# Where the last twelve expert tiles are totalled, which engine adds epsilon, and when a tile is normalised

## The chip, the core and the metric

The kernel runs on one core of a Trainium2 chip. The core has a matrix engine (TensorE, PE in the profile), a vector engine (VectorE, DVE), an engine for activations (ScalarE, ACT), a general engine (GpSimd, POOL), a queue that only issues transfers (SyncE, SP), and 16 DMA engines that all queues share. Each engine works through its own list of instructions in order; between engines, order comes from semaphores alone. The metric is the device time of one execution in microseconds.

## The reference

One transformer layer on 2048 tokens (2 sequences of 1024) of width 128, in float32: causal attention with 16 heads, residual and LayerNorm, then a feed-forward part of which this is the core, and again residual and LayerNorm:

```python
probs = softmax(x @ Wr)                       # 8 classes; the last has no expert
p, ind = top_k(probs, 2)                      # only the first of the two is used
for j in range(7):
    acc = acc + _swiglu(x, Wu[j], Wg[j], Wd[j]) * (ind[..., 0:1] == j)
out = 2.0 * p[..., 0:1] * acc + _swiglu(x, Wu_s, Wg_s, Wd_s)
x = _layernorm(x + out)                       # (x - mean) / sqrt(var + 1e-5)
```

So each token goes to at most one of seven experts, and through a shared expert in any case.

## The kernel before

The kernel has four stages: `project`, `maxima`, `attend` and `experts`. The change lies in the last, in the part that starts at about 229 us.

Ahead of it, tokens are sorted by expert. GpSimd scatters the tokens' rows into a table in memory (`d.rows`), ordered by expert and padded to tiles of 128 rows that belong to one expert each; there is room for `ROUTED` = 22 tiles. The shared expert's result plus the residual (`sums`, the "base") is scattered likewise into `d.sums`, with the token's weight in a last column, and read back as `sum_in` in three portions (`SUM_PORTIONS`). Tokens that have no expert get their final row from the base alone: their rows are normalised by `base_rows` and stored by SP (`store_base`), a chunk of 512 tokens at a time. Chunks 0 and 1 of that are ScalarE's, chunks 2 and 3 (`ACT_BASE` on) VectorE's, in the steps that `BASE_STEPS` names.

Then the tiles. TensorE's loop (`step`, line 1195) is: transpose tile i+1 (`turn_tile`), gate and up products of tile i (`gate_up`), down product of tile i-1 (`down`), which writes 128x128 results into one bank of PSUM, `ps_y[:, 0, :]`. ScalarE copies the transposed tile, copies the next expert's weights and applies the SiLU. VectorE's loop (line 1481) is written out by hand. Its step i holds, in this order: `make_hidden(i + 1)`, the product of gate and up; `copy_y(i)`, which copies the tile's result from PSUM into one of eight buffers and so frees the bank for the next `down`; in two of the steps `base_rows`; and then, for each tile k that the list `FINISH[i]` names, the normalisation of tile k-1 and the statistics of tile k. `FINISH` spreads the 22 tiles evenly over the steps 5 to 21, so that tiles 0 and 1 come in step 5 and tile 21 in step 21.

`tile_statistics(k)` is four operations: the total (result times weight, plus base), `bn_stats`, `bn_aggr`, and the variance plus epsilon. GpSimd's `root` raises that to the power -0.5, VectorE's `normalise_tile` applies mean and root, and GpSimd's `give_back` returns the 128 rows to their tokens' places by an indirect DMA, where empty slots fall out of bounds. GpSimd's own list is root(0), the wait until all four base chunks are stored (a tile's rows overwrite base rows), and then root(i), give_back(i-1) for i from 1 to 21, and the last give_back. The total has two buffers, the normalised rows four.

Of the kernel before, what the change touches and what calls it, by code (L numbers as in the profile page):

```python
# [22 lines left out]
P = 128  # L23
# [5 lines left out]
N = B * T  # L29
# [24 lines left out]

SAFE_SCORE = 64.0
EARLY = NC_Q
Y_BUFS, OUT_BUFS = 8, 4
X_PORTIONS, SUM_PORTIONS = (0, 2, 8, 15, 22), (0, 4, 12, 22)
ACT_BASE, BASE_STEPS = 2, (1, 3)


FINISH_LAG = 5
FINISH = [[k for k in range(ROUTED)
           if FINISH_LAG + k * (ROUTED - 1 - FINISH_LAG) // (ROUTED - 1) == i] for i in range(ROUTED)]

# [830 lines left out]
def experts(nc, d, m, ctx):  # L898
# [9 lines left out]
    with ExitStack() as own:  # L908
# [6 lines left out]
        def sem(name):  # L915
# [9 lines left out]
        ps_proj = {EARLY: ps_wide[:, :], EARLY + 1: ps_h[:, :]}  # L925
        ps_rank = ps_h[:, 0:NT * E_ALL].rearrange("p (t e) -> p t e", t=NT)
        ps_tot = ps_wide[:, 0:E_ALL]
        attT, late_xT = sb("attT", [P, 2, QC]), sb("xT", [P, CHUNKS - EARLY, QC])
        xT = [m.xT[:, n, :] for n in range(EARLY)] + [late_xT[:, n, :] for n in range(CHUNKS - EARLY)]
        gate, shared_hT = sb("gate", [P, 2, QC]), sb("shared_hT", [P, 2, KB, QC])  # L930
        tileT = sb("tileT", [P, 2, P])
        hT = sb("hT", [P, 2, HID])
        w_now = m.v[:, :, :].rearrange("p n c -> p (n c)").rearrange("p (two h n) -> p two h n", two=2, h=2)
        y_sb = sb("y", [P, Y_BUFS, C])
        sums = sb("sums", [P, NT, C + 1])

        was_parts = m.parts[:, :, :, :].rearrange("p i s t -> p (i s t)")
        x_in, sum_in = (was_parts[:, k * ROUTED * (C + 1):(k + 1) * ROUTED * (C + 1)]
                        .rearrange("p (t c) -> p t c", c=C + 1) for k in range(2))
        total, normal = sb("total", [P, 2, C]), sb("normal", [P, OUT_BUFS, C])  # L940
        tile_bn, tile_stats = sb("tile_bn", [P, ROUTED, 6]), sb("tile_stats", [P, ROUTED, 2])
        tile_var, tile_rstd = sb("tile_var", [P, ROUTED]), sb("tile_rstd", [P, ROUTED])
        slot_e, onehot = sb("slot_e", shape), sb("onehot", shape, BF16)
# [25 lines left out]
        weighted, sums_scattered, base_stored = sem("weighted"), sem("sums_scattered"), sem("base_stored")  # L969
        base_var, base_scaled = sem("base_var"), sem("base_scaled")  # L970
        base_normed = [sem(f"base_normed{n}") for n in range(CHUNKS)]
        totalled, tile_var_ready, tile_rooted = sem("totalled"), sem("tile_var"), sem("tile_rooted")
        tile_normed = sem("tile_normed")
        turned, tile_copied, gate_ready, up_ready = (sem("turned"), sem("tile_copied"), sem("gate_ready"),
                                                     sem("up_ready"))
        gated, hidden_ready, w_copied = sem("gated"), sem("hidden_ready"), sem("w_copied")
        down_ready, y_copied = sem("down_ready"), sem("y_copied")

        with nc.Block() as block:  # L979
            @block.sync  # L980
# [30 lines left out]
            @block.gpsimd  # L1011
            def _(pool):

                for n in range(EARLY, CHUNKS):
                    row_scales(pool, m, n, var_ready, n - EARLY + 1, scaled)

                pool.wait_ge(ctx.rows_filled, ctx.ROWS_FILLED)
                pool.wait_ge(slots_ready, 1)
                for t in range(NT):
                    pool.indirect_dma_start(  # L1020
                        out=d.rows[:, :], out_offset=bass.IndirectOffsetOnAxis(ap=slot_to[:, t:t + 1], axis=0),
                        in_=m.rows[:, t, :], in_offset=None).then_inc(scattered, 16)

                def base_scales(n):

                    chunk = slice(n * TPC, (n + 1) * TPC)
                    pool.wait_ge(base_var, n + 1)
                    pool.tensor_tensor(m.rstd[:, chunk], m.var[:, chunk], m.half[:, :], ALU.pow)\  # L1028
                        .then_inc(base_scaled, 1)
                    pool.wait_ge(base_scaled, 2 * n + 1)  # L1030
                    pool.tensor_tensor(m.centre[:, chunk], m.centre[:, chunk], m.rstd[:, chunk], ALU.mult)\
                        .then_inc(base_scaled, 1)

                def scatter_sums(n):

                    pool.wait_ge(summed, n + 1)
                    if n == 0:
                        pool.wait_ge(weighted, 1)
                        pool.wait_ge(ctx.sums_filled, 2 * 16)
                    for t in range(n * TPC, (n + 1) * TPC):  # L1040
                        pool.indirect_dma_start(
                            out=d.sums[:, :], out_offset=bass.IndirectOffsetOnAxis(ap=slot_to[:, t:t + 1], axis=0),
                            in_=sums[:, t, :], in_offset=None).then_inc(sums_scattered, 16)

                def root(i):
                    pool.wait_ge(tile_var_ready, i + 1)
                    pool.tensor_tensor(tile_rstd[:, i:i + 1], tile_var[:, i:i + 1], m.half[:, 0:1], ALU.pow)\  # L1047
                        .then_inc(tile_rooted, 1)

                def give_back(i):  # L1050
                    pool.wait_ge(tile_normed, i + 1)
                    pool.indirect_dma_start(  # L1052
                        out=d.out_rows,
                        out_offset=bass.IndirectOffsetOnAxis(ap=ids_to[:, i:i + 1], axis=0),
                        in_=normal[:, i % OUT_BUFS, :], in_offset=None,
                        bounds_check=N - 1, oob_is_err=False).then_inc(returned[i % OUT_BUFS], 16)

                base_scales(0)
                base_scales(1)
                scatter_sums(0)  # L1060
                scatter_sums(1)
                base_scales(2)
                scatter_sums(2)
                scatter_sums(3)
                base_scales(3)
                pool.wait_ge(ids_loaded, 16)
                pool.tensor_copy(ids_to[:, :], ids[:, :]).then_inc(ids_ready, 1)
                pool.wait_ge(ids_ready, 1)
                root(0)
                pool.wait_ge(base_stored, 16 * CHUNKS)  # L1070
                for i in range(1, ROUTED):
                    root(i)
                    give_back(i - 1)
                give_back(ROUTED - 1)

            @block.tensor
            def _(pe):
# [107 lines left out]

                def down(i, par):
                    pe.wait_ge(hidden_ready, i + 3)
                    pe.wait_ge(y_copied, i + 1)
                    for k in range(KB):
                        mm = pe.matmul(ps_y[:, 0, :], hT[:, par, k * P:(k + 1) * P],  # L1190
                                       m.w_d[:, expert_of(e_before), k, :].rearrange("p e n -> p (e n)"),
                                       start=k == 0, stop=k == KB - 1)
                    mm.then_inc(down_ready, 1)
# [107 lines left out]
            def _(dve):  # L1301
# [135 lines left out]

                def copy_y(i):
                    dve.wait_ge(down_ready, i + 1)
                    if i >= Y_BUFS:  # L1440
                        dve.wait_ge(totalled, i - Y_BUFS + 1)
                    dve.tensor_copy(y_sb[:, i % Y_BUFS, :], ps_y[:, 0, :]).then_inc(y_copied, 1)  # L1442

                def tile_statistics(i):

                    if i in SUM_PORTIONS:
                        dve.wait_ge(sum_loaded[SUM_PORTIONS.index(i)], 16)
                    dve.wait_ge(y_copied, i + 2)
                    dve.scalar_tensor_tensor(total[:, i % 2, :], y_sb[:, i % Y_BUFS, :],
                                             sum_in[:, i, C:C + 1], sum_in[:, i, 0:C],  # L1450
                                             ALU.mult, ALU.add).then_inc(totalled, 1)
                    dve.wait_ge(totalled, i + 1)
                    dve.bn_stats(tile_bn[:, i, :], total[:, i % 2, :]).then_inc(dve_step, 1)
                    dve.wait_ge(dve_step, step())
                    dve.bn_aggr(tile_stats[:, i, :], tile_bn[:, i, :]).then_inc(dve_step, 1)
                    dve.wait_ge(dve_step, step())
                    dve.tensor_scalar(tile_var[:, i:i + 1], tile_stats[:, i, 1:2], EPS, None, ALU.add)\  # L1457
                        .then_inc(tile_var_ready, 1)

                def normalise_tile(i):  # L1460
                    dve.wait_ge(tile_rooted, i + 1)
                    if i >= OUT_BUFS:
                        dve.wait_ge(returned[i % OUT_BUFS], 16 * (i // OUT_BUFS))
                    dve.tensor_scalar(normal[:, i % OUT_BUFS, :], total[:, i % 2, :], tile_stats[:, i, 0:1],
                                      tile_rstd[:, i:i + 1], ALU.subtract, ALU.mult).then_inc(tile_normed, 1)

                make_hidden(0, 0)
                add_shared(CHUNKS - 1)
                dve.wait_ge(summed, CHUNKS)
                dve.nop().then_inc(y_copied, 1)  # L1470
                base_statistics(CHUNKS - 1)

                def base_rows(n):
# [7 lines left out]
                for i in range(ROUTED):  # L1481
                    if i + 1 < ROUTED:
                        make_hidden(i + 1, (i + 1) % 2)
                    copy_y(i)
                    if i in BASE_STEPS:
                        base_rows(ACT_BASE + BASE_STEPS.index(i))
                    for k in FINISH[i]:
                        if k >= 1:
                            normalise_tile(k - 1)
                        tile_statistics(k)  # L1490
                normalise_tile(ROUTED - 1)


# [108 lines left out]
```

## Time and profile before

| what | us |
|---|---|
| median of 3 runs | 311.61 (310.95 to 312.09) |
| the profiled execution's own time | 310.32 |
| span of its trace | 308.1 |
| TensorE busy | 263.9 |
| ScalarE busy | 200.4 |
| GpSimd busy | 160.9 |
| VectorE busy | 130.9 |

All times in the trace count from the span's start; 2.2 us of the profiled execution lie outside the span. Busy time is an average over four stages that are limited by different things. A line of the trace names the engine, the line of the program, the operation, and the output and inputs by their names; what stands in brackets is how long the engine was idle before it and what released it.

### The profile page before, as it was taken

What the parts mean: (1) busy time and instruction counts of PE and PEld (TensorE: products, weight loads), DVE (VectorE), ACT (ScalarE), POOL (GpSimd) and SP (SyncE); (2) the same over time, 40 slices, a digit from 0 to 9 for tenths busy, and PEclk for the clock granted to TensorE, in tenths of its full rate; (3) what the DMA queues carried; (4) which work ended last, traced back from release to release, by engine and by line L of the source; (5) the groups of instructions that cost most, each with busy time, mean ns of one, the idle gap of its engine ahead of it and who ended that gap; (6) DMA issues with size and microseconds to landing.
All of it is one profiled execution on the core that took longest, in us unless ns stands there. A gap on an engine that the chain in (4) does not pass through costs nothing. (4 is left out here: it accounts for less than half of the span.)

```text
span 308.1 us, 6072 instructions
## 1 busy us (share of the span) xinstructions
PE 263.9 (86%) x2176; PEld 155.1 (50%) x2176; DVE 130.9 (42%) x389; ACT 200.4 (65%) x257; POOL 160.9 (52%) x279
## 2 busy tenths in 40 slices
PE   4999268888989799899889879999979998999960
PEld 2355112333223245323233246766749997999950
DVE  0799500202011035343011147555254456888880
ACT  2021089999999998999999924521284665656610
POOL 5888432425262575544261503057778724777773
PEclk9999859999999999999999999999999999999996
DMA  4699987735849899404000000011177173010000
GB/s 139 195 378 371 316 297 294 244 133 164 245 110 209 62 244 34 139 0 138 3 0 2 0 2 0 2 34 51 51 124 216 53 192 93 21 33 23 26 6 0
DMA packets 37807, 35.81 MB, mean 116 GB/s; under 512 B 11173, under 2 KB 27432, under 8 KB 37779
## 3 DMA queue, kind: packets, MB, share of 16 engines
q1 hardware_dynamic: 36050, 32.38, 39.4%
q0 software_dynamic: 1728, 3.05, 3.0%
q8 instruction: 18, 0.29, 0.5%
q14 instruction: 11, 0.08, 0.1%
HBM read 20.03 MB, written 15.90 MB: 117 GB/s over the span
## 5 line engine op out<-in xcount | busy, mean ns | idle before, releaser
L759 ACT ACTIVATE p_sb<-ps_s 128x1024 f32<-128x1024 f32 x144 | 133.9, 1051 | 8.8 <-PE ps_s L686 8.2
L802 POOL TENSOR_SCALAR_AFFINE_SELECT p_sb<-p_sb 128x256 f32<-128x256 f32 x128 | 49.7, 407 | 78.2 <-ACT p_sb L759 75.8
L662 PE MATMUL ps_pv<-p_sb,v_st 128*32 128x512 f32 (+3 forms) x768 | 78.1, 502 | 0.6 <-POOL p_sb L802 0.5
L686 PE MATMUL ps_s<-qT,kT 32*128 32x512 f32 (+3 forms) x384 | 37.8, 424 | 19.4 <-ACT p_sb L759 16.5
L686 PEld LDWEIGHTS ps_s<-qT,kT 32*128 32x128 f32 x384 | 17.2, 188 | 66.6 <-ACT p_sb L759 53.7
L819 DVE COPY o_sb<-ps_pv 128x512 f32<-128x512 f32 x16 | 11.0, 690 | 66.5 <-PE ps_pv L662 66.5
L662 PEld LDWEIGHTS ps_pv<-p_sb,v_st 128*32 128x32 f32 x768 | 17.9, 109 | 25.6 <-issue 20.7
L1277 ACT ACTIVATE v<-w_ug 128x1024 f32 x22 | 23.2, 1056 | 5.3 <-issue 5.3
L1190 PE MATMUL ps_y<-w_d,ex_hT 128*128 x176 | 24.0, 280 | 2.7 <-DVE ex_y L1442 2.4
L1052 POOL DMA_INDIRECT out<-ex_normal,ex_ids_to x22 | 23.1, 1050 | 4.4 <-issue 4.4
L1232 ACT ACTIVATE ex_gate<-ps_g 128x512 f32<-128x512 f32 x16 | 9.5, 593 | 24.4 <-PE ps_g L1098 24.4
L1020 POOL DMA_INDIRECT expert_in<-rows,ex_slot_to x16 | 15.6, 973 | 16.9 <-DVE ex_slot_to L1402 12.3
L1190 PEld LDWEIGHTS ps_y<-w_d,ex_hT 128*128 128x128 f32 x176 | 21.4, 192 | 4.0 <-issue 4.0
L1181 PE MATMUL ps_g<-ex_tileT,v 128*128 128x128 f32 x176 | 23.3, 276 | 0.0
L1181 PE MATMUL ps_u<-ex_tileT,v 128*128 128x128 f32 x176 | 23.3, 275 | 0.0
L1181 PEld LDWEIGHTS ps_u<-ex_tileT,v 128*128 128x128 f32 x176 | 21.4, 192 | 0.0
L1181 PEld LDWEIGHTS ps_g<-ex_tileT,v 128*128 128x128 f32 x176 | 21.4, 192 | 0.0
L1047 POOL TENSOR_TENSOR ex_tile_rstd<-ex_tile_var,half 128x1 f32<-128x1 f32 x22 | 12.4, 565 | 15.3 <-DVE ex_tile_var L1457 11.4
L1322 DVE TENSOR_TENSOR ex_shared_hT<-ps_u,ex_gate 128x512 f32<-128x512 f32 x16 | 11.0, 690 | 21.8 <-PE ps_u L1100 18.9
L825 DVE RECIPROCAL inv<-ps_pv 128x16 f32<-128x16 f32 x16 | 4.1, 258 | 37.2 <-PE ps_pv L672 37.2
L1263 ACT ACTIVATE ex_tileT<-ps_xe 128x128 f32<-128x128 f32 x22 | 6.1, 275 | 20.8 <-PE ps_xe L1172 20.8
L1435 DVE TENSOR_TENSOR ex_hT<-ps_u,ex_gate 128x512 f32<-128x512 f32 x22 | 15.2, 691 | 7.3 <-ACT ex_gate L1267 6.2
(163 smaller groups left out, 363.7 us busy)
## 6 DMA issues: line engine op xcount, KB each, us to landing
qT<-q_parts SPq DMA_DIRECT2D x8, 512.0 KB, 4.4
kT<-k_parts SPq DMA_DIRECT2D x8, 512.0 KB, 6.0
q_parts<-parts SPq DMA_DIRECT2D x4, 512.0 KB, 5.3
k_parts<-parts SPq DMA_DIRECT2D x4, 512.0 KB, 6.3
w_ug<-in_L_ffn_Wu SPq DMA_DIRECT2D x1, 1792.0 KB, 10.9
w_ug<-in_L_ffn_Wg SPq DMA_DIRECT2D x1, 1792.0 KB, 10.7
expert_in<-zeros SPq DMA_DIRECT2D x1, 1408.0 KB, 15.0
sums<-zeros SPq DMA_DIRECT2D x1, 1408.0 KB, 14.8
```

The source lines that it names most:

```text
L662: mm = pe.matmul(ps_pv[q % 2][h * VW:(h + 1) * VW, q0:QC], m.v_st[b][:, kt, h, :], p_sb[:, slot, h, at:at + width], start=j in CHUNK_START ...
L686: mm = pe.matmul(ps_s[i % S_BUFS][:, h % 2, at:at + width], m.kT[b][rows, kt * P:(kt + 1) * P], m.qT[b][rows, c * QC + q0:(c + 1) * QC], s ...
L759: act.activation(p_sb[:, (it * GROUPS + j) % P_SLOTS, 2 * pair:2 * pair + 2, :], ps_s[i % S_BUFS][:, :, :], ACT.Exp, scale=SCALE)\
L802: pool.affine_select(out=heads[:, :, a:a + P], in_=heads[:, :, a:a + P], compare_op=ALU.is_ge, fill=0.0, base=0, pattern=[[0, 2], [1, P]], ...
L819: dve.tensor_copy(o_sb[:, :], ps_pv[q % 2][:, :]).then_inc(evacuated, 1)
L1020: pool.indirect_dma_start(out=d.rows[:, :], out_offset=bass.IndirectOffsetOnAxis(ap=slot_to[:, t:t + 1], axis=0), in_=m.rows[:, t, :], in_ ...
L1047: pool.tensor_tensor(tile_rstd[:, i:i + 1], tile_var[:, i:i + 1], m.half[:, 0:1], ALU.pow)\
L1052: pool.indirect_dma_start(out=d.out_rows, out_offset=bass.IndirectOffsetOnAxis(ap=ids_to[:, i:i + 1], axis=0), in_=normal[:, i % OUT_BUFS, ...
L1181: mm = pe.matmul(bank[par][:, k * P:(k + 1) * P], w_now[:, par, half, k * P:(k + 1) * P], tileT[:, par, :], start=True, stop=True)
L1190: mm = pe.matmul(ps_y[:, 0, :], hT[:, par, k * P:(k + 1) * P], m.w_d[:, expert_of(e_before), k, :].rearrange("p e n -> p (e n)"), start=k ...
L1277: act.activation(w_now[:, par, :, :], m.w_ug[:, of, :, :].rearrange("p e h n -> p (e h) n"), ACT.Copy).then_inc(w_copied, 1)
L1435: dve.tensor_tensor(hT[:, par, :], ps_u[par][:, :], gate[:, par, :], ALU.mult)\
```

## The change

Three things at once. The results of tiles 0 to 9 are still copied into SBUF, each into a buffer of its own, but those of tiles 10 to 21 are totalled straight from PSUM; for that `down` writes alternately into `ps_y` and into `ps_h`, and waits, from tile 12 on, for the total of two tiles before. The addition of epsilon moves from VectorE to GpSimd, ahead of the root. And VectorE's loop, for each tile of its list, first makes that tile's statistics and then normalises the one before it in the list. The list itself is new: nothing before step 8, tile 0 in step 8, tiles 1 and 2 in step 9, then each tile from 10 on in its own step with one of the older tiles beside it in seven of those steps (`ORDER` is the sequence that results). The totals get four buffers. `base_rows` of chunk 3 moves from step 3 to step 6.

```diff
-ACT_BASE, BASE_STEPS = 2, (1, 3)
-FINISH_LAG = 5
-FINISH = [[k for k in range(ROUTED)
-           if FINISH_LAG + k * (ROUTED - 1 - FINISH_LAG) // (ROUTED - 1) == i] for i in range(ROUTED)]
+ACT_BASE, BASE_STEPS = 2, (1, 6)
+DIRECT, TOTALS = 10, 4
+BACKLOG = {8: (0,), 9: (1, 2), 10: (3,), 11: (4,), 13: (5,), 14: (6,), 16: (7,), 17: (8,), 19: (9,)}
+FINISH = [list(BACKLOG.get(i, ())) + ([i] if i >= DIRECT else []) for i in range(ROUTED)]
+ORDER = [k for tiles in FINISH for k in tiles]
...
+        tile_y = (ps_y[:, 0, :], ps_h[:, 0:C])
...
-                def root(i):
-                    pool.wait_ge(tile_var_ready, i + 1)
+                def root(n):
+                    i = ORDER[n]
+                    pool.wait_ge(tile_measured, n + 1)
+                    pool.tensor_scalar(tile_var[:, i:i + 1], tile_stats[:, i, 1:2], EPS, None, ALU.add)\
+                        .then_inc(tile_shielded, 1)
+                    pool.wait_ge(tile_shielded, n + 1)
                     pool.tensor_tensor(tile_rstd[:, i:i + 1], tile_var[:, i:i + 1], m.half[:, 0:1], ALU.pow)\
                         .then_inc(tile_rooted, 1)
...
                 def down(i, par):
                     pe.wait_ge(hidden_ready, i + 3)
-                    pe.wait_ge(y_copied, i + 1)
+                    if i - 2 < DIRECT:
+                        pe.wait_ge(y_taken, max(i, 1))
+                    else:
+                        pe.wait_ge(totalled, ORDER.index(i - 2) + 1)
                     for k in range(KB):
-                        mm = pe.matmul(ps_y[:, 0, :], hT[:, par, k * P:(k + 1) * P],
+                        mm = pe.matmul(tile_y[i % 2], hT[:, par, k * P:(k + 1) * P],
...
+                    if i < DIRECT:
+                        dve.wait_ge(y_taken, i + 2)
+                        y = y_sb[:, i, :]
+                    else:
+                        dve.wait_ge(down_ready, i + 1)
+                        y = tile_y[i % 2]
+                    if n >= TOTALS:
+                        dve.wait_ge(tile_normed, n - TOTALS + 1)
+                    dve.scalar_tensor_tensor(total[:, n % TOTALS, :], y, sum_in[:, i, C:C + 1],
+                                             sum_in[:, i, 0:C], ALU.mult, ALU.add).then_inc(totalled, 1)
...
-                    copy_y(i)
+                    if i < DIRECT:
+                        copy_y(i)
                     if i in BASE_STEPS:
                         base_rows(ACT_BASE + BASE_STEPS.index(i))
                     for k in FINISH[i]:
-                        if k >= 1:
-                            normalise_tile(k - 1)
-                        tile_statistics(k)
+                        n = ORDER.index(k)
+                        tile_statistics(n)
+                        if n >= 1:
+                            normalise_tile(n - 1)
```

GpSimd's list keeps its order, now by place n in `ORDER`: root(0), the wait for the stored base, then root(n), give_back(n-1).

## Rows read from the trace of the kernel before

**Rows 1.** The page: busy time by engine, and the chain that ended last.

```profile
PE 263.9 (86%) x2176; PEld 155.1 (50%) x2176; DVE 130.9 (42%) x389; ACT 200.4 (65%) x257; POOL 160.9 (52%) x279
...
POOL out L1052 7%; POOL expert_in L1020 5%; POOL ex_tile_rstd L1047 4%; PE ps_g L1181 2%; PE ps_u L1181 2%; PE ps_y L1190 2%; PE ps_g L1098 1%; PE ps_y L1109 1%; PE ps_u L1100 1%; ACT x L1252 1%; PE ps_log L1124 1%; ACT rows L893 1%; POOLq L979 1%; POOL rstd L1028 0%; POOL rstd L883 0%
```

**Rows 2.** GpSimd's timeline (start, duration in us), first and last of 21 pairs.

```profile
257.29 0.55 POOL L1047 TENSOR_TENSOR ex_tile_rstd<-ex_tile_var,half 128x1 f32<-128x1 f32 x1 [3.86 <-DMA out<-x]
258.07 1.07 POOL L1052 DMA_INDIRECT out<-ex_normal,ex_ids_to  x1 [0.23 <-issue]
259.31 0.57 POOL L1047 TENSOR_TENSOR ex_tile_rstd<-ex_tile_var,half 128x1 f32<-128x1 f32 x1 [0.16 <-DVE ex_tile_var L1457]
...
261.41 0.57 POOL L1047 TENSOR_TENSOR ex_tile_rstd<-ex_tile_var,half 128x1 f32<-128x1 f32 x1 [0.31 <-DVE ex_tile_var L1457]
...
301.05 1.09 POOL L1052 DMA_INDIRECT out<-ex_normal,ex_ids_to  x1 [0.20 <-issue]
302.45 0.97 POOL L1052 DMA_INDIRECT out<-ex_normal,ex_ids_to  x1 [0.30 <-issue]
```

**Rows 3.** Busy time, 257.3 to 298.3: PE, PEld, DVE, ACT, POOL.

```profile
257.30:298.30 41.00, 38.38 (x330) 37.10 (x328) 34.37 (x123) 22.31 (x37) 30.72 (x39) 1.00 0.07 24
```

**Rows 4.** Groups of instructions, 222 to 308.1: busy us, mean ns.

```profile
L1052 POOL DMA_INDIRECT out<-ex_normal,ex_ids_to x22 | 23.1, 1050 | 4.4 <-issue 4.4
...
L1435 DVE TENSOR_TENSOR ex_hT<-ps_u,ex_gate 128x512 f32<-128x512 f32 x22 | 15.2, 691 | 7.3 <-ACT ex_gate L1267 6.2 <-PE ps_u L1181 1.1
...
L1047 POOL TENSOR_TENSOR ex_tile_rstd<-ex_tile_var,half 128x1 f32<-128x1 f32 x22 | 12.4, 565 | 15.3 <-DVE ex_tile_var L1457 11.4 <-DMA out<-x 3.9
L1464 DVE TENSOR_SCALAR ex_normal<-ex_total,ex_tile_stats,ex_tile_rstd 128x128 f32<-128x128 f32 x22 | 7.9, 360 | 6.7 <-POOL ex_tile_rstd L1047 6.7
...
L1442 DVE COPY ex_y<-ps_y 128x128 f32<-128x128 f32 x22 | 6.2, 282 | 0.5 <-PE ps_y L1190 0.4
...
L1457 DVE TENSOR_SCALAR ex_tile_var<-ex_tile_stats 128x1 f32<-128x1 f32 x22 | 3.4, 154 | 0.8
...
L1031 POOL TENSOR_TENSOR centre<-centre,rstd 128x4 f32<-128x4 f32 x4 | 0.8, 201 | 0.3
```

**Rows 5.** GpSimd's timeline: a return's like, a root, a dependent product.

```profile
221.35 0.96 POOL L1020 DMA_INDIRECT expert_in<-rows,ex_slot_to  x1 [0.30 <-issue]
222.33 1.05 POOL L1028 TENSOR_TENSOR rstd<-var,half 128x4 f32<-128x4 f32 x1
223.47 0.20 POOL L1031 TENSOR_TENSOR centre<-centre,rstd 128x4 f32<-128x4 f32 x1
```

**Rows 6.** TensorE's timeline: down products of tiles 0, 1, 20, 21.

```profile
236.07 1.06 PE L1190 MATMUL ps_y<-w_d,ex_hT 128*128 x8
...
238.86 1.06 PE L1190 MATMUL ps_y<-w_d,ex_hT 128*128 x8
...
295.53 1.06 PE L1190 MATMUL ps_y<-w_d,ex_hT 128*128 x8
297.17 1.15 PE L1190 MATMUL ps_y<-w_d,ex_hT 128*128 x8 [0.59 <-DVE ex_y L1442]
```

**Rows 7.** VectorE's timeline: chunk 3's base rows, then one tile.

```profile
248.09 1.12 DVE L1477 TENSOR_SCALAR x<-ex_sums,stats,rstd 128x128 f32<-128x128 f32 x4 [2.20 <-POOL centre L1031]
...
251.45 0.29 DVE L1442 COPY ex_y<-ps_y 128x128 f32<-128x128 f32 x1 [0.18 <-PE ps_y L1190]
251.66 0.34 DVE L1449 SCALAR_TENSOR_TENSOR ex_total<-ex_y,parts 128x128 f32<-128x128 f32 x1
252.04 0.29 DVE L1453 BATCH_NORM_STATS2 ex_tile_bn<-ex_total 128x6 f32<-128x128 f32 x1
252.37 0.18 DVE L1455 BATCH_NORM_AGGREGATE ex_tile_stats<-ex_tile_bn 128x2 f32<-128x6 f32 x1
```

**Rows 8.** Line 990, the base stores: from issue to landing, four transfers.

```profile
DMA to landing us min/median/max: 5.6/6.5/7.1
```

More of the change, by code:

```diff
@@ L56 @@
 EARLY = NC_Q
-Y_BUFS, OUT_BUFS = 8, 4
+OUT_BUFS = 4
 X_PORTIONS, SUM_PORTIONS = (0, 2, 8, 15, 22), (0, 4, 12, 22)
-ACT_BASE, BASE_STEPS = 2, (1, 3)
-FINISH_LAG = 5
-FINISH = [[k for k in range(ROUTED)
-           if FINISH_LAG + k * (ROUTED - 1 - FINISH_LAG) // (ROUTED - 1) == i] for i in range(ROUTED)]
+ACT_BASE, BASE_STEPS = 2, (1, 6)
[3 more added lines that the diff above has]
+ORDER = [k for tiles in FINISH for k in tiles]
 UNIT = [((1, 4),), ((1, 0),), ((1, 5), (1, 7)), ((1, 1),), ((1, 2),), ((1, 3),),
@@ L933, in experts @@
         w_now = m.v[:, :, :].rearrange("p n c -> p (n c)").rearrange("p (two h n) -> p two h n", two=2, h=2)
-        y_sb = sb("y", [P, Y_BUFS, C])
+        y_sb = sb("y", [P, DIRECT, C])
         sums = sb("sums", [P, NT, C + 1])
@@ L939, in experts @@
                         .rearrange("p (t c) -> p t c", c=C + 1) for k in range(2))
-        total, normal = sb("total", [P, 2, C]), sb("normal", [P, OUT_BUFS, C])
+        total, normal = sb("total", [P, TOTALS, C]), sb("normal", [P, OUT_BUFS, C])
         tile_bn, tile_stats = sb("tile_bn", [P, ROUTED, 6]), sb("tile_stats", [P, ROUTED, 2])
@@ L971, in experts @@
         base_normed = [sem(f"base_normed{n}") for n in range(CHUNKS)]
-        totalled, tile_var_ready, tile_rooted = sem("totalled"), sem("tile_var"), sem("tile_rooted")
+        totalled, tile_measured, tile_rooted = sem("totalled"), sem("tile_measured"), sem("tile_rooted")
+        tile_shielded = sem("tile_shielded")
         tile_normed = sem("tile_normed")
@@ L976, in experts @@
         gated, hidden_ready, w_copied = sem("gated"), sem("hidden_ready"), sem("w_copied")
-        down_ready, y_copied = sem("down_ready"), sem("y_copied")
+        down_ready, y_taken = sem("down_ready"), sem("y_taken")
         with nc.Block() as block:
@@ L1043, in scatter_sums, with give_back @@
                             in_=sums[:, t, :], in_offset=None).then_inc(sums_scattered, 16)
-                def root(i):
-                    pool.wait_ge(tile_var_ready, i + 1)
+                def root(n):
[4 more added lines that the diff above has]
+                    pool.wait_ge(tile_shielded, n + 1)
                     pool.tensor_tensor(tile_rstd[:, i:i + 1], tile_var[:, i:i + 1], m.half[:, 0:1], ALU.pow)\
                         .then_inc(tile_rooted, 1)
-                def give_back(i):
-                    pool.wait_ge(tile_normed, i + 1)
+                def give_back(n):
+                    i = ORDER[n]
+                    pool.wait_ge(tile_normed, n + 1)
                     pool.indirect_dma_start(
@@ L1054, in give_back @@
                         out_offset=bass.IndirectOffsetOnAxis(ap=ids_to[:, i:i + 1], axis=0),
-                        in_=normal[:, i % OUT_BUFS, :], in_offset=None,
-                        bounds_check=N - 1, oob_is_err=False).then_inc(returned[i % OUT_BUFS], 16)
+                        in_=normal[:, n % OUT_BUFS, :], in_offset=None,
+                        bounds_check=N - 1, oob_is_err=False).then_inc(returned[n % OUT_BUFS], 16)
                 base_scales(0)
@@ L1070, in _ @@
                 pool.wait_ge(base_stored, 16 * CHUNKS)
-                for i in range(1, ROUTED):
-                    root(i)
-                    give_back(i - 1)
+                for n in range(1, ROUTED):
+                    root(n)
+                    give_back(n - 1)
                 give_back(ROUTED - 1)
@@ L1439, in copy_y @@
                     dve.wait_ge(down_ready, i + 1)
[L1440 to L1453, printed above, removed]
-                    dve.wait_ge(dve_step, step())
[L1455 to L1464, printed above, removed]
+                    dve.tensor_copy(y_sb[:, i, :], tile_y[i % 2]).then_inc(y_taken, 1)
+                def tile_statistics(n):
+                    i = ORDER[n]
+                    portion = max(k for k in range(len(SUM_PORTIONS) - 1) if SUM_PORTIONS[k] <= i)
+                    dve.wait_ge(sum_loaded[portion], 16)
+                    if i < DIRECT:
[8 more added lines that the diff above has]
+                                             sum_in[:, i, 0:C], ALU.mult, ALU.add).then_inc(totalled, 1)
+                    dve.wait_ge(totalled, n + 1)
+                    dve.bn_stats(tile_bn[:, i, :], total[:, n % TOTALS, :]).then_inc(dve_step, 1)
+                    dve.wait_ge(dve_step, step())
+                    dve.bn_aggr(tile_stats[:, i, :], tile_bn[:, i, :]).then_inc(tile_measured, 1)
@@ L1465, in normalise_tile @@
+                def normalise_tile(n):
+                    i = ORDER[n]
+                    dve.wait_ge(tile_rooted, n + 1)
+                    if n >= OUT_BUFS:
+                        dve.wait_ge(returned[n % OUT_BUFS], 16 * (n // OUT_BUFS))
+                    dve.tensor_scalar(normal[:, n % OUT_BUFS, :], total[:, n % TOTALS, :], tile_stats[:, i, 0:1],
                                       tile_rstd[:, i:i + 1], ALU.subtract, ALU.mult).then_inc(tile_normed, 1)
@@ L1469, in _ @@
                 dve.wait_ge(summed, CHUNKS)
-                dve.nop().then_inc(y_copied, 1)
+                dve.nop().then_inc(y_taken, 1)
                 base_statistics(CHUNKS - 1)
```

## The prediction, made before the changed kernel was run

> **What bounds the kernel now.** I read the page first, then the last stretch engine by engine. The busy line makes TensorE look like the limit (86% of the span) and GpSimd like a bystander (52%), but that is an average over all stages [rows 1]. The chain that ended last is what sets the end, and it is led by GpSimd with 17%, of which 7% are the returns of finished tiles (the indirect DMAs of line 1052) and 4% the roots of line 1047 [rows 1]. So the second view is GpSimd's timeline over the expert tiles [rows 2]. The reader is to see one long train: the root of tile 1 starts at 257.29, released by the landing of the base rows' store, and from there root and return alternate until 302.14; one more return ends at 303.42, and the span ends 4.7 us later. The train holds 21 pairs of one root and one return, (302.14 - 257.29) / 21 = 2.136 us each. TensorE's last matmuls begin at 297.17 [rows 6], 6.2 us before the last return is issued.
>
> Is GpSimd the limit of the train, or does it wait in it? A pair holds 0.57 us of root, 0.20 of gap and about 1.05 of return [rows 2, 4]. Where the next operand is long ready, GpSimd goes from a return to the next operation in 0.02 us: an indirect DMA that starts at 221.35 and takes 0.96 is followed by a root at 222.33 [rows 5]; I reckon with 0.03. So a pair could take 0.57 + 0.20 + 1.05 + 0.03 = 1.85 us; the other 0.29 is waiting for VectorE, whose epsilon addition is named as the releaser of the roots [rows 2]. VectorE in turn is nearly full in this stretch (34.37 us of 41.00) and GpSimd has 30.72 [rows 3]. Two engines thus run in step, and neither has much room.
>
> **The change part by part.** The sum is a date, the end of the last return, and it has three terms: when the train starts, what a pair costs, and what follows.
>
> *The start.* Before, VectorE makes the first tile's statistics in its step 5; the new list has the first in step 8 (tile 0) and the next in step 9 (tiles 1 and 2). The train can't start before tile 1's statistics, since a return stands behind the next tile's root in GpSimd's program. Step 9 waits, ahead of them, for the copy of tile 9's result, and so for its last product. Products follow one another by 2.79 us (236.07 to 238.86) while nothing holds TensorE [rows 6]; tile 9's starts at 236.07 + 9 x 2.79 = 261.18 and lasts 1.06. Then by VectorE's own distances: copy 0.04 later, total 0.21 after that, 0.38 to the statistics, 0.33 to the aggregate, 0.18 for it [rows 7], and 0.10 until GpSimd starts. That is 263.48, against 257.29: **6.2 us later**.
>
> *The base rows moved* from step 3 to step 6 take their 1.12 us of VectorE with them, and with them chunk 3's store on the SP queue, which GpSimd awaits behind tile 0's root. Today VectorE stands 2.20 us ahead of them [rows 7]; that wait goes. In step 6 they follow the copy of tile 6 (product at 252.81, copy 253.9) and end about 255.3. The store's landing takes 5.6 to 7.1 us [rows 8], so the wait ends at 262.5 at the latest, a microsecond before tile 1's statistics. I cost it at nothing; the statistics of step 9 are its cover, and without them each microsecond of it would be one on the end. Behind it on SP stand only the final waits; the loads of the sums are issued before it and have a store less beside them.
>
> *The pair.* It gets one more operation, a 128x1 addition on GpSimd, and a wait for it ahead of the root. No row shows that addition. The nearest are the 128x4 products, 0.20 us each, which also follow a root by a wait on their own engine: 222.33 + 1.05 = 223.38, next at 223.47, so 0.09 [rows 4, 5]. I take 0.20 + 0.08, since their form (small operands, a simple operation) is the closest. From below it could be nothing, if the sequencer hides it in the 0.2 us ahead of the return; from above it is as dear as the root itself, 0.57 + 0.08. What VectorE then needs per pair is 0.89 us from the total to the aggregate's end and a normalisation of 0.36 [rows 4, 7], and per step one product of hidden rows, 0.69. A step with two tiles takes 3.2 us at most, and GpSimd's two pairs over 4; for a step with one, it is 1.94 against 2.13. So VectorE no longer holds GpSimd, and the wait of 0.29 goes: the normalisation stands behind the next statistics, when its root is done. The pair becomes 0.20 + 0.08 + 0.57 + 0.20 + 1.05 + 0.03 = **2.13 us**: what the better order saves, the added operation takes. 21 pairs cost 44.7 us against 44.85.
>
> The Trainium skill (GPSIMD Engine Reference, Engine selection) advises against this move: elementwise work is to go to VectorE rather than GpSimd. Here the rows bear it out for a tiny operand: VectorE's epsilon costs 0.15 us [rows 4] on an engine that the new order relieves, and GpSimd's substitute is estimated at 0.28 on the one that then sets the pace.
>
> *Copies and banks.* Twelve copies of 0.28 us leave VectorE [rows 4], and two banks let the product of one tile run while the other is read. TensorE's stops go: tile 20's product starts at 295.53 today, 3.7 us behind 236.07 + 20 x 2.79 = 291.87 [rows 6]. The total now reads PSUM; bound from both sides by the copy (0.28) and today's total (0.34) [rows 4, 7], and off the path in either case. The new waits of TensorE for the total of two tiles before stand behind VectorE, which is paced by GpSimd: 19 pairs from step 10 on, 19 x 2.13 = 40.5 us, against 12 steps of 2.79 = 33.5 us for TensorE. Those stops are covered by the train, and TensorE's gain isn't on the path. The four buffers of totals and of normalised rows are free several pairs ahead, and a return lands long before its buffer comes round.
>
> *The sum.* 263.48 + 21 x 2.13 - 0.03 + 1.28 (the last return with its gap, 302.14 to 303.42) = 309.4, against 303.42: **+6.0 us**. On the profiled execution's 310.32 us that is 316.3; that execution lies 1.3 us below the median of the runs, 311.61, and on the median it is 317.6.
>
> **The rivals.**
>
> (a) *Not slower: the addition costs nothing.* Place: the 0.2 us between root and return. The train ends no later than today when a pair takes (303.42 - 1.25 - 263.48) / 21 = 1.84 us, which is today's floor without any addition. For it: GpSimd's gaps ahead of each return are idle. Against: the dependent root must wait for the addition, and the 128x4 products show their 0.2 us in full [rows 5]. It gives 311.6 (pair 1.85: +0.1).
>
> (b) *Faster: TensorE leads.* If the end follows TensorE, the 3.7 us of its stops come off: 307.9. That asks GpSimd for 21 pairs in (303.42 - 3.7 - 1.25 - 263.48) / 21 = 1.67 us, less than root, gap and return take by themselves. TensorE's busy share in the stretch speaks for it, 38.38 of 41.00 us against GpSimd's 30.72 [rows 3]. The Trainium skill (Perfetto Trace Analysis, Identifying the Most-Contended Engine) says to pick the engine to optimise by occupancy, for TensorE by its weight loads; by that rule TensorE, with 37.10 us of loads, is the engine to relieve, and the change does so. The chain speaks against the rule here.
>
> (c) *Slower still: GpSimd goes on waiting in each pair.* The gap ahead of a root stays at the 0.31 of today [rows 2] or the addition costs as much as a root: a pair of 2.4 to 2.5, +11.7 to +13.8, so 323 to 325. For it: the two engines hand a result to and fro in every pair. Against: by the starts above tile n's statistics are ready about a microsecond before GpSimd wants them.
>
> **How the numbers follow.** A measurement can tell about 0.5%, 1.6 us, from no change. My forecast, a pair of 2.0 to 2.25 (+3.3 to +8.5), gets 0.74; (a), pairs up to 1.92, 0.10; (b) 0.05; (c) 0.11. Predicted 317.6. The range leaves out (b), (c) and the lower part of (a): from a pair of 1.93 (+1.8, 313.4) to one of 2.32 (+10.0, 321.6). Slower by over 0.5%: 0.74 + 0.11 and a little of (a), 0.86; within: 0.08; faster: 0.06.
>
> **What would show it.** GpSimd's timeline decides: the root of tile 1 near 263.5 (start right), 21 pairs at 2.13 with a gap near 0.03 after each return (pace right), the addition at 0.20 with 0.08 behind it. TensorE's products should run at 2.79 until about tile 11 and then stop for VectorE, and VectorE should wait for roots. The prediction is wrong if the first return comes before 260, or if a pair comes near 1.84.

## The result, and the profile after

| | median us | profiled execution | its span |
|---|---|---|---|
| kernel before | 311.28 | 310.32 | 308.1 |
| changed kernel | 319.88 | 319.45 | 317.6 |

The ratio is 1.0282, with an interval of 1.0247 to 1.0317: the change costs 8.6 us by the medians and 9.1 us between the two profiled executions. (The median before was 311.61 of three runs; a fourth brings it to 311.28.) The forecast was 317.6 us, slower, in a range of 313.4 to 321.6.

The page of the changed kernel, busy time by engine and two parts of the chain that ended last:

```profile
PE 263.9 (83%) x2176; PEld 154.9 (49%) x2176; DVE 125.5 (40%) x355; ACT 200.4 (63%) x257; POOL 168.4 (53%) x301
...
POOL 18%; PE 14%; issue 4%; ACT 2%; DVE 2%; POOLq 1%; ACTq 0%; DVEq 0%
POOL out L1060 7%; POOL expert_in L1023 5%; POOL ex_tile_rstd L1054 4%; PE ps_g L1189 3%; PE ps_u L1189 3%; POOL ex_tile_var L1051 2%; PE ps_y L1201 1%; PE ps_g L1106 1%; PE ps_y L1117 1%; PE ps_h L1201 1%; PE ps_u L1108 1%; ACT x L1263 1%; PE ps_log L1132 1%; POOLq L982 1%; ACT rows L894 1%
```

Against [rows 1], the returns and roots keep their 7% and 4%, and the added operation, `ex_tile_var`, appears in the chain with 2%. GpSimd is the only engine whose busy time rose, from 160.9 to 168.4 us; VectorE's fell by 5.4.

GpSimd's timeline in the changed kernel, from the conversion of the token numbers over the root of the first tile and the first two pairs to the last two returns (start, duration; in brackets the idle time before it and what ended it):

```profile
248.26 0.20 POOL L1075 CAST ex_ids_to<-ex_ids 128x22 uint32<-128x22 f32 x1
261.20 0.24 POOL L1051 TENSOR_SCALAR ex_tile_var<-ex_tile_stats 128x1 f32<-128x1 f32 x1 [12.73 <-DVE ex_tile_stats L1471]
261.52 0.58 POOL L1054 TENSOR_TENSOR ex_tile_rstd<-ex_tile_var,half 128x1 f32<-128x1 f32 x1
263.87 0.22 POOL L1051 TENSOR_SCALAR ex_tile_var<-ex_tile_stats 128x1 f32<-128x1 f32 x1 [1.77 <-DVE ex_tile_stats L1471]
264.17 0.58 POOL L1054 TENSOR_TENSOR ex_tile_rstd<-ex_tile_var,half 128x1 f32<-128x1 f32 x1
264.95 1.15 POOL L1060 DMA_INDIRECT out<-ex_normal,ex_ids_to  x1 [0.21 <-issue]
266.14 0.25 POOL L1051 TENSOR_SCALAR ex_tile_var<-ex_tile_stats 128x1 f32<-128x1 f32 x1
266.48 0.57 POOL L1054 TENSOR_TENSOR ex_tile_rstd<-ex_tile_var,half 128x1 f32<-128x1 f32 x1
267.24 1.15 POOL L1060 DMA_INDIRECT out<-ex_normal,ex_ids_to  x1 [0.19 <-issue]
...
310.49 1.15 POOL L1060 DMA_INDIRECT out<-ex_normal,ex_ids_to  x1 [0.19 <-issue]
311.94 0.97 POOL L1060 DMA_INDIRECT out<-ex_normal,ex_ids_to  x1 [0.30 <-issue]
```

This is to be read beside [rows 2]. The train starts at 263.87 and not at 257.29, and what released it is VectorE's statistics, no longer the store. Inside it, the gap after a return is 0.04 us (264.95 + 1.15 = 266.10, next at 266.14), where GpSimd used to wait for VectorE. A pair takes (311.64 - 263.87) / 21 = 2.275 us against 2.136. The last return ends at 312.91 against 303.42.

Who waits for whom has turned round. The changed kernel's list of waits over its last stretch (total us, times, longest):

```profile
DVE ex_normal L1478 <- POOL ex_tile_rstd L1054: 16.8, 20, 1.9
POOL ex_tile_var L1051 <- DVE ex_tile_stats L1471: 14.5, 2, 12.7
...
PE ps_h L1201 <- DVE ex_hT L1446: 7.0, 4, 3.0
```

VectorE now waits 16.8 us for roots (6.7 before, [rows 4]), GpSimd only twice, at the start, and TensorE waits for VectorE's hidden rows. Busy time over the train itself, 263.9 to 311.6, in the columns of [rows 3]:

```profile
263.90:311.60 47.70, 31.96 (x270) 30.47 (x268) 28.62 (x93) 17.84 (x30) 41.16 (x63) 0.94 0.06 20
```

GpSimd's 41.16 us, with 0.19 us ahead of each of the 21 returns, 0.08 ahead of each root and 0.04 after each return, make 47.6 of the 47.70 us: inside the train GpSimd waits for no other engine. So the granted clock of TensorE, 0.94 in this stretch against 1.00 before (the column behind the five engines), is not on the path.

### The profile page after: what moved, and what is told of

The parts are those of the page before. It is cut to its first block and busy times, and to the rows that moved or that the text cites. A ratio compares the mean times of both kernels' runs of the same rounds, so it can differ in the third digit from the quotient of the medians.

```text
span 317.6 us, 6065 instructions
## 1 busy us (share of the span) xinstructions
PE 263.9 (83%) x2176; PEld 154.9 (49%) x2176; DVE 125.5 (40%) x355; ACT 200.4 (63%) x257; POOL 168.4 (53%) x301
## 5 line engine op out<-in xcount | busy, mean ns | idle before, releaser
L760 ACT ACTIVATE p_sb<-ps_s 128x1024 f32<-128x1024 f32 x144 | 134.0, 1051 | 8.8 <-PE ps_s L687 8.2
L1060 POOL DMA_INDIRECT out<-ex_normal,ex_ids_to x22 | 25.1, 1142 | 4.4 <-issue 4.4
L1044 POOL DMA_INDIRECT sums<-ex_sums,ex_slot_to x16 | 15.5, 969 | 5.0 <-issue 5.0
L1201 PE MATMUL ps_h<-w_d,ex_hT 128*128 x88 | 12.0, 280 | 7.0 <-DVE ex_hT L1446 7.0
L1117 PEld LDWEIGHTS ps_y<-w_d,ex_shared_hT 128*128 128x128 f32 x128 | 14.8, 192 | 1.0 <-DVE ex_shared_hT L1333 0.5
```

The lines of the kernel that those rows point to most:

```text
L760: act.activation(p_sb[:, (it * GROUPS + j) % P_SLOTS, 2 * pair:2 * pair + 2, :], ps_s[i % S_BUFS][:, :, :], ACT.Exp, scale=SCALE)\
L1044: pool.indirect_dma_start(out=d.sums[:, :], out_offset=bass.IndirectOffsetOnAxis(ap=slot_to[:, t:t + 1], axis=0), in_=sums[:, t, :], in_of ...
L1060: pool.indirect_dma_start(out=d.out_rows, out_offset=bass.IndirectOffsetOnAxis(ap=ids_to[:, i:i + 1], axis=0), in_=normal[:, n % OUT_BUFS, ...
L1117: mm = pe.matmul(ps_y[:, t, :], shared_hT[:, n % 2, k, t * P:(t + 1) * P], m.w_d[:, SHARED, k, :], start=k == 0, stop=k == KB - 1)
L1201: mm = pe.matmul(tile_y[i % 2], hT[:, par, k * P:(k + 1) * P], m.w_d[:, expert_of(e_before), k, :].rearrange("p e n -> p (e n)"), start=k ...
```

## The experiments

Profiled executions reach the expert tiles at dates up to 3 us apart, though the programs don't differ ahead of them: the conversion of the token numbers starts at 247.99 in the kernel before, at 248.26 in the changed one, at 248.2 to 251.1 in those below. The date goes with the clock granted to TensorE much earlier. In every run the clock falls between 32 and 36 us, where TensorE is busy for 0.2 to 2.4 us, after 3.6 or more from 28 to 32; it stands at 0.50 (the lower of its levels, 1.2 and 2.4 GHz) from 36 to 40 us and is back at 1.00 by 52. Its mean from 30 to 60 us is 0.83 in the three runs with the conversion at 248.0 to 248.3, 0.77 in the five at 249.6 to 250.4, and 0.72 in the two at 250.8 and 251.1. So the table counts from that conversion: to the start of the train, and to the end of the last return. Each ratio is to the kernel before as it ran beside that kernel (medians 311.28 for the changed kernel, 311.95 for the next four rows, 312.38 for the last four). The row of the kernel before, from GpSimd's timeline:

```profile
247.99 0.20 POOL L1067 CAST ex_ids_to<-ex_ids 128x22 uint32<-128x22 f32 x1
```

| kernel | to start | pair | to last return | against before | ratio to before (interval) |
|---|---|---|---|---|---|
| before | 9.30 | 2.136 | 55.43 | | |
| changed | 15.61 | 2.275 | 64.65 | +9.22 | 1.0282 (1.0247 to 1.0317) |
| changed, epsilon on VectorE | 15.77 | 1.840 | 55.67 | +0.24 | 1.0015 (0.9992 to 1.0038) |
| changed, base rows in step 3 | 15.63 | 2.276 | 64.70 | +9.27 | 1.0316 (1.0285 to 1.0347) |
| that, and the list from step 5 | 8.75 | 2.276 | 57.83 | +2.40 | 1.0106 (1.0061 to 1.0151) |
| that, and epsilon on VectorE | 8.67 | 1.966 | 51.24 | -4.19 | 0.9878 (0.9837 to 0.9919) |
| changed, epsilon added twice | 15.60 | 2.566 | 70.75 | +15.32 | one run, 325.4 us |
| changed, addition in the root's form | 15.58 | 2.167 | 62.37 | +6.94 | 1.0193 (1.0143 to 1.0242) |
| before, epsilon on GpSimd | 9.43 | 2.276 | 58.50 | +3.07 | 1.0076 (1.0039 to 1.0114) |
| before, normalised behind | 9.07 | 2.010 | 52.55 | -2.88 | 0.9903 (0.9868 to 0.9939) |

**Epsilon on VectorE again, in the changed kernel.** Theory 1 is that of the prediction: the start of the train and GpSimd's own work set the end. The addition goes from GpSimd's `root` into VectorE's `tile_statistics`.

```diff
-                    pool.wait_ge(tile_measured, n + 1)
-                    pool.tensor_scalar(tile_var[:, i:i + 1], tile_stats[:, i, 1:2], EPS, None, ALU.add)\
...
+                    dve.wait_ge(tile_measured, n + 1)
+                    dve.tensor_scalar(tile_var[:, i:i + 1], tile_stats[:, i, 1:2], EPS, None, ALU.add)\
```

> The changed kernel with epsilon added on VectorE again, all else kept. Theory 1 (the train of roots and returns on GpSimd sets the end, and GpSimd is busy throughout): the train starts 0.2 us later, near 264.1, and a pair loses the addition with its gap, 0.33 us: 1.94 if the return keeps its 1.15 us, 1.84 if the return falls back to 1.05. The last return ends at 264.1 + 21 x 1.94 + 1.25 = 306.1 (or 304.0), so 313 (or 311) us of time against 319.9. Theory 2 (the pair is long because GpSimd and VectorE wait for one another): the operation only changes engines, the pair stays near 2.2, and the time at 318 to 320. Theory 3 (the train starts late because the base rows' store moved to step 6): says nothing of the pair, and the start stays.

GpSimd's timeline in this run:

```profile
267.83 0.60 POOL L1051 TENSOR_TENSOR ex_tile_rstd<-ex_tile_var,half 128x1 f32<-128x1 f32 x1
268.62 1.03 POOL L1057 DMA_INDIRECT out<-ex_normal,ex_ids_to  x1 [0.20 <-issue]
269.69 0.58 POOL L1051 TENSOR_TENSOR ex_tile_rstd<-ex_tile_var,half 128x1 f32<-128x1 f32 x1
270.45 1.04 POOL L1057 DMA_INDIRECT out<-ex_normal,ex_ids_to  x1 [0.18 <-issue]
```

The pair falls to 1.840 us and the return to 1.03: the branch of theory 1 in which the return becomes shorter too. Theory 2 falls: the operation did not merely change engines. So on GpSimd the addition costs 2.275 - 1.840 = 0.435 us per pair, 21 x 0.435 = 9.1 us in all. What is left of the change, a start 6.5 us later and a pair 0.296 shorter (21 x 0.296 = 6.2), comes out even: 312.44 us against 311.95 in the same runs.

**Base rows back in step 3**, `ACT_BASE, BASE_STEPS = 2, (1, 3)`.

> The changed kernel with the base rows of chunk 3 back in VectorE's step 3. Theory 1 (the start is set by step 9's statistics of tile 1): the store lands near 257, nobody waits for it, the train starts at 263.9 as before this edit, and the time stays within 0.5 us of 319.9. Theory 3 (the store's landing sets the start): the train starts 4 to 5 us earlier and the time falls to about 315.

The train starts 15.63 us after the conversion, as in the changed kernel (15.61), released by VectorE's statistics as there, and the last return is 0.05 us apart:

```profile
265.20 0.22 POOL L1051 TENSOR_SCALAR ex_tile_var<-ex_tile_stats 128x1 f32<-128x1 f32 x1 [1.80 <-DVE ex_tile_stats L1471]
```

Theory 3 falls. The median, 321.17, is 1.3 us above that of the changed kernel, where at most 0.5 was expected; in the profiled executions the conversion itself came 1.3 us later here (249.57 against 248.26), so there the difference lies ahead of the train.

**The list from step 5**, with the base rows in step 3.

```diff
-BACKLOG = {8: (0,), 9: (1, 2), 10: (3,), 11: (4,), 13: (5,), 14: (6,), 16: (7,), 17: (8,), 19: (9,)}
+BACKLOG = {5: (0,), 6: (1,), 7: (2,), 8: (3,), 9: (4, 5), 11: (6,), 13: (7,), 15: (8,), 17: (9,)}
```

> The changed kernel with the base rows back in step 3 and a list that begins in step 5 (tiles 0, 1, 2, 3 in steps 5 to 8, 4 and 5 in step 9, 6 to 9 in steps 11, 13, 15, 17; tiles 10 to 21 in their own steps as before). Theory 1: the train starts at 257.3, when the store has landed, and keeps its pair of 2.28 us, so the last return ends at 257.3 + 21 x 2.28 + 1.25 = 306.3, 6.6 us earlier than in the changed kernel: 313.3 us, still 2 us above the kernel before. Theory 2: with one tile in most steps VectorE paces GpSimd by TensorE's 2.79 us, and the time stays at 317 to 320.

GpSimd's timeline, the start of the train:

```profile
258.64 0.22 POOL L1051 TENSOR_SCALAR ex_tile_var<-ex_tile_stats 128x1 f32<-128x1 f32 x1 [3.38 <-DMA out<-x]
```

The landing of the store releases the train now, 6.9 us earlier than in the changed kernel, and the last return ends 6.8 us earlier, with the pair at 2.276 as in the run above. Theory 2, a pace set by TensorE, falls. The start is a term of its own and goes one to one into the end.

**Both together.**

> Both edits: epsilon on VectorE, base rows in step 3, the list that begins in step 5. Theory 1: the start of 257.3 and the pair of 1.94 add up to a last return at 257.3 + 21 x 1.94 + 1.25 = 299.3; the last tile's product is an equal bound, 5.1 us from its end to the last return's, which gives about 300. So 3 to 4 us less than the kernel before: 307.5 to 308.5 us. Theory 2: no better than the kernel before, 311 to 313 us.

Counted from the conversion, the last return ends 4.19 us earlier than in the kernel before; the median is 308.29 us and the ratio 0.9878: this version beats both. Its chain that ended last, at the end of the tiles (date, us):

```profile
292.92 0.89 PE ps_g L1186 x8
293.81 0.89 PE ps_u L1186 x8
294.70 0.91 PE ps_y L1198 x8
295.61 0.04 DVEq L1462
295.64 0.04 issue
295.69 0.36 DVE ex_total L1463
```

TensorE's down products follow one another by 2.79 us from the second to the twentieth tile, 2.82 at most. TensorE sets the end now, as the chain shows, and the pair of 1.966 holds waits of GpSimd again. How much of this is owed to the two banks and how much to the later normalisation, this run can't tell; the last run below bears on it.

**Epsilon added twice**, to price the operation alone.

```diff
-                    pool.wait_ge(tile_shielded, n + 1)
+                    pool.wait_ge(tile_shielded, 2 * n + 1)
+                    pool.tensor_scalar(tile_var[:, i:i + 1], tile_stats[:, i, 1:2], EPS, None, ALU.add)\
+                        .then_inc(tile_shielded, 1)
+                    pool.wait_ge(tile_shielded, 2 * n + 2)
```

> The changed kernel with GpSimd's addition of epsilon made twice, one after the other, before each root (the second writes the same value). It prices the operation by itself. Theory 1: each pair of 2.28 us gets one more operation with its gap, 0.25 + 0.08, and becomes 2.61; 21 pairs add 6.9 us, about 327 us in all. If each operation that stands between two returns also lengthens the return (1.03 us with the root alone, 1.15 with an addition), the return becomes 1.25 to 1.27, the pair 2.72 and the time about 329. Theory 2 (the engines wait for one another): part of the operation is taken up by waiting, and the pair grows by less than 0.2.

Groups of GpSimd's instructions in this run (busy us, mean ns; line 1051 is the first addition, 1054 the second):

```profile
L1063 POOL DMA_INDIRECT out<-ex_normal,ex_ids_to x22 | 25.1, 1142 | 4.4 <-issue 4.4
L1057 POOL TENSOR_TENSOR ex_tile_rstd<-ex_tile_var,half 128x1 f32<-128x1 f32 x22 | 12.5, 569 | 1.8
L1051 POOL TENSOR_SCALAR ex_tile_var<-ex_tile_stats 128x1 f32<-128x1 f32 x22 | 5.4, 245 | 14.9 <-DVE ex_tile_stats L1474 14.2
L1054 POOL TENSOR_SCALAR ex_tile_var<-ex_tile_stats 128x1 f32<-128x1 f32 x22 | 4.6, 208 | 1.8
```

The pair grows by 0.29, not by 0.33 or more: the second addition takes 0.21 and its gap 0.08, and the return stays as it was (mean 1.142 in both kernels, the short last one included). All of it reaches the end, 21 x 0.29 = 6.1 us of the 70.75 - 64.65. That is against theory 2 again. The first addition behind a return takes 0.04 more than one behind another, and the second doesn't lengthen the return further.

**The addition in the root's form.**

```diff
-                    pool.tensor_scalar(tile_var[:, i:i + 1], tile_stats[:, i, 1:2], EPS, None, ALU.add)\
+                    pool.tensor_tensor(tile_var[:, i:i + 1], tile_stats[:, i, 1:2], eps_col[:, 0:1], ALU.add)\
...
```

> The changed kernel with the addition in another form: epsilon stands in a column of its own, filled once while GpSimd is idle, and a tensor-tensor addition takes the place of the addition of a constant, so that all arithmetic of the train has the root's form. If the longer return (1.15 against 1.03 us) comes with any added operation: addition 0.20, return 1.15, pair 2.22, about 318.7 us. If it comes with the other form of operation between returns: addition 0.20, return 1.03, pair 2.11, about 316.5 us.

Groups of GpSimd's instructions in this run:

```profile
L1061 POOL DMA_INDIRECT out<-ex_normal,ex_ids_to x22 | 23.9, 1088 | 4.4 <-issue 4.4
...
L1052 POOL TENSOR_TENSOR ex_tile_var<-ex_tile_stats,ex_eps_col 128x1 f32<-128x1 f32 x22 | 4.4, 201 | 15.0 <-DVE ex_tile_stats L1474 14.4
```

Neither branch: the addition takes its 0.20, but the return 1.09, half way between 1.03 and 1.15, and the pair 2.167 where 2.22 or 2.11 was expected. The median of 318.87 us meets the first branch's 318.7 by chance: in the profiled execution, 319.14 us, the conversion came 2 us later than in the changed kernel's. The form of the operation matters, and so does its presence. What lengthens the return stays open.

**The kernel before with epsilon on GpSimd alone.**

> The kernel before with one part of the change alone: epsilon is added on GpSimd. Start of the train as before, 257.3. Theory 1: the pair can't be shorter than GpSimd's own 2.28 us (it was 2.14 with waits), so 21 pairs cost at least 3 us more: 314.5 to 316.5 us. Theory 2 (what counts is the way to and fro, which gets shorter on VectorE by as much as it grows on GpSimd): within 1 us of the kernel before.

Pair 2.276, the same as in the changed kernel in spite of the old order, and 3.07 us more to the last return, as theory 1 has it: of the 21 x 0.435 = 9.1 us of the addition, the waits of the old order take up the rest. With that much work per pair GpSimd has no wait left that another order could take away.

**The kernel before with the later normalisation alone** (the two lines of VectorE's loop exchanged, four buffers of totals).

> The kernel before with another part of the change alone: a tile is normalised behind the next one's statistics, with four buffers of totals. Theory 1: the waits of 0.29 us per pair go, GpSimd's own pair is 1.84 us, and the end comes by TensorE and the last tile instead of by the train: 2 to 4 us faster than the kernel before, 308 to 310 us. If VectorE, which still makes the copies and the addition, is as full as GpSimd, the waits stay and the time with them: 311 to 312 us.

A gain of 2.88 us to the last return, ratio 0.9903. The waits for the epsilon of VectorE, 11.4 us before with the first included [rows 4], are 2.2 us in all:

```profile
POOL ex_tile_rstd L1047 <- DMA out<-x: 3.6, 1, 3.6
...
POOL ex_tile_rstd L1047 <- DVE ex_tile_var L1459: 2.2, 3, 0.9
```

That stretch begins at 259, after the first tile's statistics, so the long first wait of 4.7 us isn't in it; the later waits were 6.7 us before. The pair is 2.010 and not the 1.84 of GpSimd's own work, because TensorE leads here already, with one bank and all copies in place. The profile page of this run, the chain that ended last by engine:

```profile
PE 26%; POOL 6%; issue 3%; DVE 2%; ACT 2%; POOLq 1%; ACTq 0%
```

TensorE's stops up to tile 20's product, over 20 x 2.79 = 55.8 us, are 0.9 us in this run, 3.7 before and none in the early list with epsilon on VectorE. So it is the order of VectorE's work that takes most of them away. The two banks and the missing copies alone were not tried; the early list that has them ends 1.3 us sooner (51.24 against 52.55), and that is all that they and the list can have added there.

## Why the prediction held, and where it was off

*The start* was put at 263.48, 6.2 us late. It came at 263.87, and measured from the conversion 15.61 - 9.30 = 6.3 us late. The statistics of step 9 released it, as the timeline shows, and the list alone (base rows in step 3 on both sides) moved it back.

*The base rows* were costed at nothing, and moving them back changed nothing (64.70 against 64.65). The bound on the landing was too long: 5.6 to 7.1 us was read from transfers that ran beside others [rows 8], and chunk 3's store, the last of the four, lands 2.8 us after its issue in the changed kernel. The cover was so much larger.

*The pair* is the term that was mis-sized: 2.13 forecast, 2.275 measured, so 21 x 0.145 = 3.0 us of the 9.2. It lies above the band of 2.0 to 2.25 that had most of the chance, and inside the range only because that went on to 2.32. The addition was 0.25 and not 0.20, and the return 1.15 and not 1.05. The estimate took the addition's price from a like operation and looked for it in the operation alone; it did not ask whether an operation ahead of a return changes the return, although the rows have 0.96 us for an indirect DMA right behind another [rows 5] and a mean of 1.05 behind a root [rows 4]. The gaps (0.08, 0.19, 0.04) and the root were right. The other half of that step, that VectorE's wait of 0.29 goes, held: without the addition the pair is 1.840, where 1.85 was worked out as the floor. The break-even of rival (a) is confirmed by the same run: with a pair of 1.84 the kernel is as fast as before, 1.0015. Its reason, an addition that costs nothing, is not: the idle 0.19 us ahead of each return stayed.

*The sum* thus reads +6.3 for the start and 21 x (2.275 - 2.136) = +2.9 for the pairs, 9.2 in all, where 6.0 was forecast, 6.2 for the start and -0.1 for the pairs.

*Rival (b)*, TensorE leading, was wrong for the changed kernel: TensorE's stops up to tile 20's product did not go but grew from 3.7 to 8.4 us, and moved to the products of tile 12 and later, 3.0 us at the longest (that of tile 21). TensorE does lead once the two other terms are undone, and the rival's price was right: 0.9878 of 311.61 is 307.8, where 307.9 was worked out. There the rule of the Trainium skill (Perfetto Trace Analysis, Identifying the Most-Contended Engine) points to the right engine: over the train TensorE has 37.34 us busy and 36.97 of weight loads out of 41.30, GpSimd 33.95. Over the train of the changed kernel it does so too, and names GpSimd, 41.16 against 31.96 and 30.47. In the kernel before it named TensorE where the chain named GpSimd; there one change of order, which leaves TensorE's work as it is, gave 2.9 us, by way of TensorE's stops. The advice of the Trainium skill (GPSIMD Engine Reference, Engine selection) to keep elementwise work on VectorE is borne out: the addition takes 0.25 us on GpSimd against 0.15 on VectorE, and with its gap and the longer return it costs 0.435 us per pair, where on VectorE, in the changed order, it was off the path. *Rival (c)*, waits that stay, falls: the gap after a return is 0.04.

*TensorE's copies and banks* off the path: held. The first product that waits is tile 12's:

```profile
270.46 1.15 PE L1201 MATMUL ps_y<-w_d,ex_hT 128*128 x8 [0.47 <-DVE ex_hT L1446]
```

The stops name VectorE's hidden rows, 9.9 us in all, and never the total of two tiles before. The prediction gave the end of TensorE's stops to the copies and banks; the run with the later normalisation alone shows that the order does most of it. One reading of the rows was off and changes nothing: in the kernel before, TensorE's last product starts 5.3 us ahead of the issue of the last return, 302.45, and 6.2 ahead of its end.

## What to carry to other kernels

When a chain of small operations on one engine sets the end, price a change by two numbers, when the chain can start and what one link costs, and ask of the engine with the greatest busy share only where it would take the lead. A wait that a better order removes can be spent only once: here its 6.2 us paid for two thirds of an operation moved onto the very engine that sets the pace, and the rest and the later start were left over. Of a change in three parts, try the parts, and in which kernel matters: the later normalisation was worth 2.9 us in the kernel before, until TensorE led; the addition cost 9.1 in the changed kernel, but 3.1 in the old order, where it took up waits; the late list cost 6.8.

## What the runs showed that was not expected

The time of an indirect DMA on GpSimd goes with what the engine did just before it. A scatter or a return right behind another takes 0.96 or 0.97 us [rows 2, 5]; a return behind a root alone takes 1.03 in most cases; behind a tensor-tensor addition and a root 1.09; behind an addition of a constant and a root 1.15, and a second addition of the same kind adds nothing (1.15 again). So the kind of the operations between two such DMAs goes with it more than their number; but that is not all. In the kernel before, about every fourth return behind a root alone took 1.09, as at 301.05 [rows 2], and with the list from step 5 the first three returns behind an addition and a root took 1.09 to 1.10 where the later ones took 1.15. The mechanism was not found.
